# A transformer layer on eight cores: attention scores in four 64x64 tiles of the array instead of two of 64x128

## The chip, the cores and the metric

The kernel runs on all 8 cores of one Trainium2 chip as one program, each core on its own half of one sequence. The metric is the device time of the slowest core in microseconds; lower is better. The engines are named as in the profile: PE is TensorE's matmuls and PEld its weight loads, DVE is VectorE, ACT ScalarE, POOL GpSimd, SP SyncE.

## The reference, cut to what matters

One pre-norm layer on x of shape (4, 4096, 1024), with 16 heads of width 64:

```python
qkv = (layernorm(x) @ Wqkv + bqkv).reshape(B, S, 3, H, D)      # D = 64
q, k, v = ...                                                   # rope on q and k
scores = jnp.einsum('bhqd,bhkd->bhqk', q, k) / jnp.sqrt(D)
w = jax.nn.softmax(scores, axis=-1)
attn = jnp.einsum('bhqk,bhkd->bhqd', w, v)
out = attn @ Wo + bo                                            # then a second layernorm and residuals
x = x + ffn(layernorm(x))                                       # 1024 -> 4096, exact gelu, -> 1024
```

Each core computes 2048 query tokens of one sequence against all of its 4096 keys.

## The kernel before, in words

Everything is written by hand: each engine has one program, and all of them walk one list of events, `SCHED`, made by `schedule()`; semaphores tie the engines together. The work has three stages.

First a prologue: layer norm, transposes (L879) and the first projections (L933) with the whole array, 128 rows by 128 columns.

Then the attention stage. It has 32 blocks (a pair of heads p and 512 queries each) of 32 steps (128 keys each), 1024 steps in all. In step n PE computes the scores of both heads of the pair (event "S", L983): two matmuls of 64 rows (one head's width) by 128 columns (128 keys) with 512 queries streaming, one in rows 0 to 63 of the array (`lo`) and one in rows 64 to 127 (`hi`). They write the two halves of one of two score buffers in PSUM (`ps`, two banks each). ACT takes the exponential of the buffer (L1161) into one of eight slots of `ring`, and PE multiplies a slot with the values (event "PV", L1010, 64 rows by 65 columns, again lo and hi). S of step n waits until the exponential of step n-2 is done, by the semaphore `exp`; the exponential of step n waits for `scr`, which the last matmul of S raises.

Between S and PV, PE does other work in slices. Eight steps make a cycle (t = 0 to 7). In t = 0 to 5 a cycle may hold one "item": 32 matmuls of a projection, the output projection or the first FFN matrix (event "I", L943), cut in parts of 6, 6, 6, 6, 4 and 4 matmuls, all 64 rows by 128 columns, lo and hi in turn. PV is shared out so that each of the eight steps has the same number of matmuls: 2 in t = 0 to 3, 4 in t = 4 and 5, 8 in t = 6 and 7. With an item a step is thus 10 matmuls, five lo and hi pairs. Cycles 1 to 52 each hold a projection item, and 55 of the cycles 70 to 127 hold a later item (all but 73, 75 and 76): 107 cycles with an item. Cycles 53 to 69 and those three hold none. Two small events use other shapes: "G" (L956, 128 rows by 32 columns, one matmul with `gsel`, 36 times in the attention stage between the S and the PV of a t = 6 step, and 12 times in the prologue, most of them between two groups of L933), and "TT" (L867, transposes with the whole array, 12 times here).

Last comes the FFN's tail with the whole array (L1036, L1080), after the last score.

PE's order is fixed by `SCHED`; PE runs its matmuls in that order and waits on semaphores where the code says so. In the built program each matmul carries the tile of the array that it uses: S, PV and the items all use tiles of 64x128.

Of the kernel before, what the change touches and what calls it, by code (L numbers as in the profile page):

```python
# [13 lines left out]
S = 4096  # L14
# [111 lines left out]
def pv_steps(n):  # L126


    t = (n + 5) % 8
    first, many = n - (3, 4, 4, 5, 5, 6, 5, 6)[t], (1, 1, 2, 4)[t // 2]  # L130

    if t < 2 and first % KC == 0:
        many = 0
    if 2 <= t < 4 and first % KC == 1:
        first, many = first - 1, 2
    return [x for x in range(first, first + many) if 0 <= x < NSTEP], t % 2
# [159 lines left out]
def build_nc():  # L296
# [76 lines left out]
    with (  # L373
# [30 lines left out]
        def ln_tile(t):  # L404
            return ring[:, (t % 2) * DM:(t % 2) * DM + DM]
# [10 lines left out]
        q_t, ao_t, pvc = qao[:, 0:1024], qao[0:64, 1024:2048], pvcb[0:65, :]  # L416
# [62 lines left out]
        def banks(i):  # L479
            b = (0, 2, 6)[i % 3] if i < ENDS[0] else 6 if i < INSIDE else 2 * (i % 2)  # L480
            return ps[:, b * 512:b * 512 + 512], ps[:, b * 512 + 512:b * 512 + 1024]
# [12 lines left out]
        def its_before(it, par):  # L494

            return (it - par) // 2 + 1 if it >= par else 0
# [347 lines left out]
        def _(tensor):  # L844


            lo, hi = slice(0, 64), slice(64, 128)
# [17 lines left out]
            def transposes(u, bank):  # L865
                for dc in range(NDC):
                    last = tensor.transpose(  # L867
                        bank[:, dc * 128:(dc + 1) * 128],
                        ln3_tile(u)[:, dc * 128:(dc + 1) * 128], ident_b[:, :])
                last.then_inc(sb.h("trw"), 1)  # L870
            for kind, i, k in SCHED:
                if kind == "T":
# [5 lines left out]
                    for dc in range(NDC):  # L878
                        last = tensor.transpose(  # L879
                            tr_b[:, dc * 128:(dc + 1) * 128],  # L880
                            ln_tile(i)[:, dc * 128:(dc + 1) * 128], ident_b[:, :])
                    last.then_inc(sb.h("tr"), 1)
                if kind == "I":
# [39 lines left out]
                    if k == 9:  # L923
                        for y in range(2):
                            for dc in range(NDC):
                                lhs, rhs = lhs_rhs(slice(0, 128), dc, y)
                                last = tensor.matmul(
                                    banks(i)[y], lhs, rhs,
                                    start=(dc == 0), stop=(dc == NDC - 1))
                    elif i < ENDS[0]:  # L930
                        for dc in range(NDC):
                            lhs, rhs = lhs_rhs(slice(0, 128), dc, k)
                            last = tensor.matmul(  # L933
                                banks(i)[k], lhs, rhs,
                                start=(dc == 0), stop=(dc == NDC - 1))
                    else:
                        if k >= 1:
                            tensor.wait_ge(sb.h("part"), 5 * (i - ENDS[0]) + k)
                        for dc in PART_DC[k]:
                            for y in range(2):  # L940
                                half = (lo, hi)[(y + k) % 2]
                                lhs, rhs = lhs_rhs(half, dc, y)
                                last = tensor.matmul(  # L943
                                    banks(i)[y], lhs, rhs,
                                    start=(dc == 0 and k == 0),
                                    stop=(dc == NDC - 1 and k == 5),
                                    tile_position=(half.start, 0))
# [4 lines left out]
                elif kind == "G":  # L952
                    tensor.wait_ge(sb.h("sqs"), i + 1)
                    if i >= 1:
                        tensor.wait_ge(sb.h("nmax"), i)
                    tensor.matmul(  # L956
                        nsq_b, gsel[:, :], sq_s[:, (i % 2) * 512:(i % 2) * 512 + 512],
                        start=True, stop=True, tile_position=(0, 96),
                    ).then_inc(sb.h("nsq"), 1)
                elif kind == "N":  # L960
                    tensor.wait_ge(sb.h("nbr"), i + 1)
                    tensor.wait_ge(sb.h("evac"), N_AFTER[i])
                    tensor.matmul(
                        ps[:, 3072:3076], avg[96:128, :], nbr_t[96:128, 4 * i:4 * i + 4],
                        start=True, stop=True, tile_position=(96, 0),
                    ).then_inc(sb.h("nm"), 1)
                    guards = i + 1
                elif kind == "S":
                    n = i
                    j, kc = divmod(n, KC)  # L970
                    p, qi = BLOCKS[j]
                    if kc == 0:
                        tensor.wait_ge(sb.h("qd%d" % (j % 2)), 16 * (j // 2 + 1))
                        if j == 0:
                            tensor.wait_ge(sb.h("evac"), ENDS[0])
                    if kc % 4 == 0 and j == FIRST[p // 2]:
                        it = ITS.index((0, p // 2, kc // 4))
                        tensor.wait_ge(sb.h("kq%d" % (it % 2)), 128 * its_before(it, it % 2))
                    if n >= 2:
                        tensor.wait_ge(sb.h("exp"), n - 1)  # L980
                    for hh, half in ((0, lo), (1, hi)):
                        b = (n % 2) * 1024 + hh * 512
                        last = tensor.matmul(  # L983
                            ps[:, b:b + 512],
                            k_fm[half, p * S + kc * 128:p * S + kc * 128 + 128],
                            q_t[half, (j % 2) * 512:(j % 2) * 512 + 512],
                            start=True, stop=True, tile_position=(half.start, 0))
                    last.then_inc(sb.h("scr"), 1)
                elif kind == "PV":
                    steps = pv_steps(i)[0]  # L990
                    j = steps[0] // KC
                    p = BLOCKS[j][0]
                    if k == 0:
                        tensor.wait_ge(sb.h("exp"), steps[-1] + 1)
                        if halves >= 1:
                            tensor.wait_ge(sb.h("pv"), halves)
                        if steps[0] % KC == 0:
                            if j >= 1:
                                tensor.wait_ge(sb.h("pvf"), j)
                            tensor.wait_ge(sb.h("evac"), LAST_V[p // 4] + 1)  # L1000
                        halves += 1
                    else:
                        tensor.wait_ge(sb.h("pva"), halves)
                    for n in steps:
                        kc = n % KC
                        for half in (lo, hi):
                            hh = (half.start // 64 + k) % 2
                            r0 = (n % RING) * 1024 + hh * 512
                            v0 = ((p * KC + kc) * 2 + hh) * 65
                            last = tensor.matmul(  # L1010
                                pv_b[hh][0:65, :],
                                v_tm[half, v0:v0 + 65], ring[half, r0:r0 + 512],
                                start=(kc == 0 and k == 0), stop=(kc == KC - 1 and k == 1),
                                tile_position=(half.start, 0))
                    last.then_inc(sb.h(("pva", "pv")[k]), 1)
                elif kind == "TT":

                    tensor.wait_ge(sb.h("l3"), i + 1)
                    tensor.wait_ge(sb.h("evac"), issued)
                    if i >= 1:  # L1020
                        tensor.wait_ge(sb.h("tvw"), i)
                    transposes(i, ps[:, 3072:3584].bitcast(BF16))
# [24 lines left out]
            for u in range(12, NTO):  # L1047
# [3 lines left out]
                for y in range(2):  # L1051
                    for dc in range(NDC):
                        lhs, rhs = o_lhs_rhs(slice(0, 128), u, dc, y)
                        last = tensor.matmul(
                            banks(i)[y], lhs, rhs, start=(dc == 0), stop=(dc == NDC - 1))
# [16 lines left out]
            for f in range(48, 64):  # L1072
# [3 lines left out]
                for y in range(2):  # L1076
                    for dc in range(NDC):
                        b = (2 * (f % 2) + y) * 512
                        lhs, rhs = f_lhs_rhs(slice(0, 128), f, dc, y)
                        last = tensor.matmul(  # L1080
                            ps[:, b:b + 512], lhs, rhs, start=(dc == 0), stop=(dc == NDC - 1))
# [114 lines left out]
        def _(vector):  # L1196
# [70 lines left out]
            for kind, i, k in SCHED:  # L1267
# [33 lines left out]
                if kind == "R" and k == 1:  # L1301
# [5 lines left out]
                        ALU.mult, ALU.mult).then_inc(sb.h("nb"), 1)  # L1307
                if kind == "I" and whole(i, k) and i >= NBASE:
                    what, _, arg = ITEMS[i]
                    vector.wait_ge(sb.h("item"), i + 1)  # L1310
                    if what == "O":
# [207 lines left out]
```

## Time and profile before

| | |
|---|---|
| median of the runs | 1762.73 us (2 runs, 1760.74 and 1764.72) |
| profiled execution, span of the slowest core (core 3) | 1763.4 us |
| all cores | 1731.2 to 1763.4 us |
| PE busy / ACT busy / DVE busy | 90% / 72% / 37% |
| attention stage (first to last exponential) | 163 to 1424 us of the span |

The profiled execution's own time is its span, 0.7 us above the median of the runs. In the attention stage PE and ACT work side by side on a ring of two score buffers, so what matters is the pace of the steps and which of the two engines the other waits for. Starts of instructions are to be read rather than busy times, since matmuls overlap: one lasts some 0.38 us from first to last record, and the next pair starts earlier than that.

### The profile page before, as it was taken

What the parts mean: (1) busy time and instruction counts of PE and PEld (TensorE: products, weight loads), DVE (VectorE), ACT (ScalarE), POOL (GpSimd) and SP (SyncE); (2) the same over time, 40 slices, a digit from 0 to 9 for tenths busy, and PEclk for the clock granted to TensorE, in tenths of its full rate; (3) what the DMA queues carried; (4) which work ended last, traced back from release to release, by engine and by line L of the source; (5) the groups of instructions that cost most, each with busy time, mean ns of one, the idle gap of its engine ahead of it and who ended that gap; (6) DMA issues with size and microseconds to landing.
All of it is one profiled execution on the core that took longest, in us unless ns stands there. A gap on an engine that the chain in (4) does not pass through costs nothing.

```text
span 1763.4 us, 35770 instructions; the slowest of 8 cores (1731.2 to 1763.4 us)
## 1 busy us (share of the span) xinstructions
PE 1581.3 (90%) x11876; PEld 791.2 (45%) x11876; DVE 645.0 (37%) x913; ACT 1268.4 (72%) x1288; POOL 451.4 (26%) x453
## 2 busy tenths in 40 slices
PE   2998999999999998588889999999898888999997
PEld 1443544454554553233445545554344433444443
DVE  3894666354433663000632353221531122501001
ACT  3564888898998888699789988998687743441220
POOL 0653344233211334003401430004323003122101
PEclk9998999999999999899999999999899999999999
DMA  9969546898622456702436534446445367594411
GB/s 224 288 213 217 158 148 137 113 148 135 133 86 62 125 151 94 161 17 67 101 87 167 159 114 118 131 138 208 138 133 190 121 210 256 187 312 167 143 49 72
DMA packets 127195, 259.09 MB, mean 147 GB/s; under 512 B 29104, under 2 KB 72240, under 8 KB 121776
## 3 DMA queue, kind: packets, MB, share of 16 engines
q0 software_dynamic: 48944, 116.41, 29.2%
q1 hardware_dynamic: 78080, 140.39, 25.7%
q8 instruction: 109, 1.79, 0.4%
q14 instruction: 62, 0.51, 0.1%
HBM read 214.52 MB, written 77.73 MB: 166 GB/s over the span
## 4 chain that ended last, share of the span: by engine, by line
PE 66%; DMA 12%; DVE 7%; ACT 7%; issue 5%; SPq 1%; POOL 1%; DVEq 0%; ACTq 0%; POOLq 0%
PE ps L943 19%; PE ps L1010 18%; PE ps L1036 11%; PE ps L983 9%; ACT ring L1161 6%; PE ps L1080 3%; PE ps L933 3%; DMA wbuf<-wv 2%; DMA wbuf<-w1b_s 2%; DMA den<-pvcb 1%; DMA recb<-rec_s 1%; DMA sq_s<-attn_s 1%; DMA rec_s<-rec 1%; SPq L769 1%; DMA csn<-pre_s 1%
## 5 line engine op out<-in xcount | busy, mean ns | idle before, releaser
L1161 ACT ACTIVATE ring<-ps,negB_t 128x1024 bf16<-128x1024 f32 x1024 | 1098.8, 1116 | 170.7 <-PE ps L983 154.6
L1010 PE MATMUL ps<-ring,v_tm 64*65 64x512 bf16 x4096 | 632.8, 383 | 33.0 <-DVE pvcb L1392 32.0
L983 PE MATMUL ps<-qao,k_fm 64*128 64x512 bf16 x2048 | 420.1, 384 | 37.7 <-ACT ring L1161 34.8
L1010 PEld LDWEIGHTS ps<-ring,v_tm 64*65 64x65 bf16 x4096 | 248.7, 108 | 260.2 <-issue 139.0
L943 PE MATMUL ps<-k_fm,wbuf 64*128 64x512 bf16 x1376 | 203.4, 387 | 23.5 <-DVE k_fm L1278 11.8
L983 PEld LDWEIGHTS ps<-qao,k_fm 64*128 64x128 bf16 x2048 | 127.0, 95 | 166.4 <-issue 100.2
L1316 DVE COPY csn<-ps 128x1024 f32<-128x1024 f32 x48 | 58.8, 1225 | 306.9 <-PE ps L943 290.0
L642 POOL TENSOR_TENSOR sq_t<-stg 128x512 bf16<-128x512 bf16 x48 | 50.5, 1051 | 298.4 <-DVE stg L1222 295.4
L943 PEld LDWEIGHTS ps<-k_fm,wbuf 64*128 64x128 bf16 x1376 | 81.2, 95 | 97.5 <-issue 63.4
L512 POOL DMA_DIRECT2D wbuf<-w1b_s x48 | 25.9, 541 | 383.2 <-PE ps L943 347.4
L1209 DVE TENSOR_SCALAR rope_t<-ps,bkq_s 128x512 f32<-128x512 f32 x36 | 27.2, 755 | 166.3 <-PE ps L943 166.3
L1411 DVE TENSOR_TENSOR pvcb<-ps,pvcb 128x1024 f32<-128x1024 f32 x8 | 9.8, 1222 | 212.2 <-PE ps L1036 190.2
L943 PE MATMUL ps<-k_fm,lnT 64*128 64x512 bf16 x512 | 74.6, 381 | 3.4 <-DVE negB_t L1383 3.4
L1392 DVE COPY pvcb<-ps 65x1024 f32<-65x1024 f32 x32 | 39.0, 1220 | 93.8 <-PE ps L1010 93.4
L1358 DVE TENSOR_TENSOR v_tm<-ps,bvb_s 128x512 bf16<-128x512 f32 x64 | 41.2, 688 | 55.2 <-PE ps L943 48.3
L1402 DVE TENSOR_TENSOR qao<-pvcb,recb 64x1024 bf16<-64x1024 f32 x32 | 41.5, 1296 | 52.9 <-DMA recb<-rec_s 52.7
L943 PE MATMUL ps<-lnT,wbuf 64*128 64x512 bf16 x384 | 57.8, 391 | 2.8 <-DVE negB_t L1383 2.8
L933 PE MATMUL ps<-wbuf,lnT 128*128 128x512 bf16 x256 | 59.6, 379 | 0.3 <-DMA wbuf<-wv 0.3
L943 PE MATMUL ps<-lnT,k_fm 64*128 64x512 bf16 x384 | 54.9, 376 | 4.8 <-DVE v_tm L1358 4.8
L648 POOL TENSOR_TENSOR sq_s<-sq_t 128x512 bf16<-128x512 bf16 x48 | 55.3, 1152 | 9.7 <-POOL sq_t L643 9.4
L643 POOL TENSOR_TENSOR sq_t<-stg 128x512 bf16<-128x512 bf16 x48 | 55.5, 1156 | 0.0
L879 PE MATMUL ps<-ident_b,ring 128*128 128x128 bf16 x256 | 21.3, 231 | 33.8 <-ACT ring L1106 20.7
(169 smaller groups left out, 1755.8 us busy)
## 6 DMA issues: line engine op xcount, KB each, us to landing
wbuf<-w1b_s POOLq DMA_DIRECT2D x48, 512.0 KB, 5.1
pre_s<-csn SPq DMA_DIRECT2D x48, 512.0 KB, 6.1
lnT<-ln_s POOLq DMA_DIRECT2D x20, 1024.0 KB, 6.8
k_fm<-pre_s SPq DMA_DIRECT2D x27, 512.0 KB, 6.6
k_fm<-x SPq DMA_DIRECT2D x24, 512.0 KB, 11.8
csn<-pre_s SPq DMA_DIRECT2D x21, 512.0 KB, 6.7
csn<-csk SPq DMA_DIRECT2D x32, 256.0 KB, 4.0
csn<-snk SPq DMA_DIRECT2D x32, 256.0 KB, 4.8
```

What stands on the lines that cost most here:

```text
L642: gpsimd.tensor_mul(sq_t[:, 0:512], e, e).then_inc(sb.h("sqa"), 1)
L643: gpsimd.tensor_mul(sq_t[:, 512:1024], o, o).then_inc(sb.h("sqb"), 1)
L648: gpsimd.tensor_add(sq_s[:, (it % 2) * 512:(it % 2) * 512 + 512], sq_t[:, 0:512], sq_t[:, 512:1024]).then_inc(sb.h("sqs"), 1)
L933: last = tensor.matmul(banks(i)[k], lhs, rhs, start=(dc == 0), stop=(dc == NDC - 1))
L943: last = tensor.matmul(banks(i)[y], lhs, rhs, start=(dc == 0 and k == 0), stop=(dc == NDC - 1 and k == 5), tile_position=(half.start, 0))
L983: last = tensor.matmul(ps[:, b:b + 512], k_fm[half, p * S + kc * 128:p * S + kc * 128 + 128], q_t[half, (j % 2) * 512:(j % 2) * 512 + 512] ...
L1010: last = tensor.matmul(pv_b[hh][0:65, :], v_tm[half, v0:v0 + 65], ring[half, r0:r0 + 512], start=(kc == 0 and k == 0), stop=(kc == KC - 1 ...
L1036: last = tensor.matmul(ps[:, b:b + 512], h1_at(q, hc)[:, tok:tok + 128], w2_at(hc)[:, h * 512:(h + 1) * 512], start=(hc == 0), stop=(hc == ...
L1080: last = tensor.matmul(ps[:, b:b + 512], lhs, rhs, start=(dc == 0), stop=(dc == NDC - 1))
L1161: scalar.activation(ring[:, (n % RING) * 1024:(n % RING) * 1024 + 1024], ps[:, b:b + 1024], AF.Exp, bias=negB_t[:, p:p + 1], scale=0.125). ...
L1316: vector.tensor_copy(csn[:, (arg % 2) * 1024:(arg % 2) * 1024 + 1024], pair(i),).then_inc(sb.h("evac"), 1)
L1402: vector.tensor_tensor(ao_t, pvc[0:64, :], recb[0:64, :], ALU.mult).then_inc(sb.h("ao"), 1)
```

## The change

A step's scores are computed by four matmuls in place of two. Each takes 64 of the 128 keys and uses a tile of 64 rows by 64 columns of the array: (lo, columns 0 to 63), (hi, columns 0 to 63), (lo, columns 64 to 127), (hi, columns 64 to 127). Each still streams 512 queries, and each writes 64 partitions of the PSUM bank that held the whole result before. The semaphore is raised by the last of the four. Nothing else is changed: PV, the items and the small events keep their tiles, and the built program carries 4096 matmuls of tile 64x64 where 2048 of 64x128 were.

```diff
-                    for hh, half in ((0, lo), (1, hi)):
-                        b = (n % 2) * 1024 + hh * 512
-                        last = tensor.matmul(
-                            ps[:, b:b + 512],
-                            k_fm[half, p * S + kc * 128:p * S + kc * 128 + 128],
-                            q_t[half, (j % 2) * 512:(j % 2) * 512 + 512],
-                            start=True, stop=True, tile_position=(half.start, 0))
+                    for col in (0, 64):
+                        for hh, half in ((0, lo), (1, hi)):
+                            b = (n % 2) * 1024 + hh * 512
+                            k0 = p * S + kc * 128 + col
+                            last = tensor.matmul(
+                                ps[col:col + 64, b:b + 512],
+                                k_fm[half, k0:k0 + 64],
+                                q_t[half, (j % 2) * 512:(j % 2) * 512 + 512],
+                                start=True, stop=True, tile_position=(half.start, col))
                     last.then_inc(sb.h("scr"), 1)
```

On PE, in the part of a cycle with a projection item where a G stands between S and PV (`ring`, `v_tm`: PV; `qao`, `k_fm`: S; `lnT`, `wbuf`: item; `sq_s`, `gsel`: G), this is the order before:

```order
L1010 MATMUL ps<-ring,v_tm 65x512 x4
L983 MATMUL ps<-qao,k_fm 128x512 x2
L956 MATMUL ps<-sq_s,gsel 32x512
L1010 MATMUL ps<-ring,v_tm 65x512 x8
L983 MATMUL ps<-qao,k_fm 128x512 x2
L1010 MATMUL ps<-ring,v_tm 65x512 x8
L983 MATMUL ps<-qao,k_fm 128x512 x2
L943 MATMUL ps<-lnT,wbuf 128x512 x6
```

and this after:

```order
L1012 MATMUL ps<-ring,v_tm 65x512 x4
L985 MATMUL ps<-qao,k_fm 64x512 x4
L956 MATMUL ps<-sq_s,gsel 32x512
L1012 MATMUL ps<-ring,v_tm 65x512 x8
L985 MATMUL ps<-qao,k_fm 64x512 x4
L1012 MATMUL ps<-ring,v_tm 65x512 x8
L985 MATMUL ps<-qao,k_fm 64x512 x4
L943 MATMUL ps<-lnT,wbuf 128x512 x6
```

Nothing changes its place: S has four matmuls of 64 output partitions for two of 128, the line numbers behind it move by two, and everything around it stands where it stood. In the whole list of matmul events up to the end of the scores the tile's shape changed 126 times from one event to the next before, and changes 2092 times now.

## Rows read from the trace of the kernel before

**Rows 1.** The page: the span, and the clock by slices (tenths of full speed).

```profile
span 1763.4 us, 35770 instructions; the slowest of 8 cores (1731.2 to 1763.4 us)
...
PEclk9998999999999999899999999999899999999999
```

**Rows 2.** Busy time by stretch: length, each engine's busy time (instructions), granted clock, DMA.

```profile
163.00:690.00 527.00, 498.67 (x4267) 260.56 (x4263) 268.44 (x399) 465.68 (x430) 167.87 (x180) 0.98 0.60 127
...
738.00:836.00 98.00, 78.78 (x580) 33.62 (x580) 8.13 (x10) 97.63 (x97) 15.71 (x12) 1.00 0.16 42
836.00:1424.00 588.00, 541.11 (x4662) 284.15 (x4658) 190.85 (x218) 512.67 (x517) 128.83 (x128) 0.97 0.47 141
```

**Rows 3.** Timeline of PE in a cycle with an item: start, length, instructions.

```profile
1147.05 0.41 PE L983 MATMUL ps<-qao,k_fm 64*128 64x512 bf16 x2
1147.27 0.84 PE L943 MATMUL ps<-k_fm,wbuf 64*128 64x512 bf16 x6
...
1148.13 0.41 PE L983 MATMUL ps<-qao,k_fm 64*128 64x512 bf16 x2
...
1152.45 0.41 PE L983 MATMUL ps<-qao,k_fm 64*128 64x512 bf16 x2
1152.79 1.05 PE L1010 MATMUL ps<-ring,v_tm 64*65 64x512 bf16 x8
...
1155.93 0.41 PE L983 MATMUL ps<-qao,k_fm 64*128 64x512 bf16 x2
```

**Rows 4.** Timeline of ACT in a cycle without an item.

```profile
753.07 9.29 ACT L1161 ACTIVATE ring<-ps,negB_t 128x1024 bf16<-128x1024 f32 x9
```

**Rows 5.** Timeline of PE in the same cycle; in brackets the wait and its releaser.

```profile
755.47 0.39 PE L983 MATMUL ps<-qao,k_fm 64*128 64x512 bf16 x2 [0.49 <-ACT ring L1161]
...
759.48 0.39 PE L983 MATMUL ps<-qao,k_fm 64*128 64x512 bf16 x2 [0.18 <-ACT ring L1161]
...
760.67 0.41 PE L983 MATMUL ps<-qao,k_fm 64*128 64x512 bf16 x2
```

**Rows 6.** Timeline of PE around a G in a t = 6 step.

```profile
603.81 0.41 PE L983 MATMUL ps<-qao,k_fm 64*128 64x512 bf16 x2
604.15 0.39 PE L956 MATMUL ps<-sq_s,gsel 128*32 128x512 bf16 x1
604.47 1.05 PE L1010 MATMUL ps<-ring,v_tm 64*65 64x512 bf16 x8
605.36 0.38 PE L983 MATMUL ps<-qao,k_fm 64*128 64x512 bf16 x2
```

**Rows 7.** Timeline of the weight loads around the same G.

```profile
603.60 0.12 PEld L983 LDWEIGHTS ps<-qao,k_fm 64*128 64x128 bf16 x2
604.15 0.09 PEld L956 LDWEIGHTS ps<-sq_s,gsel 128*32 128x32 bf16 x1 [0.42 <-issue]
```

**Rows 8.** Timeline of PE around a G in the prologue, where its neighbours use 128x128.

```profile
58.45 1.89 PE L933 MATMUL ps<-lnT,k_fm 128*128 128x512 bf16 x8
60.27 0.39 PE L956 MATMUL ps<-sq_s,gsel 128*32 128x512 bf16 x1
60.59 1.90 PE L933 MATMUL ps<-wbuf,lnT 128*128 128x512 bf16 x8
62.33 0.61 PE L879 MATMUL ps<-ident_b,ring 128*128 128x128 bf16 x8
```

**Rows 9.** The page's groups: weight loads of PV and of S, mean ns of one.

```profile
L1010 PEld LDWEIGHTS ps<-ring,v_tm 64*65 64x65 bf16 x4096 | 248.7, 108 | 260.2 <-issue 139.0
...
L983 PEld LDWEIGHTS ps<-qao,k_fm 64*128 64x128 bf16 x2048 | 127.0, 95 | 166.4 <-issue 100.2
```

**Rows 10.** What PE waited for from 163 to 1424 us: total, times, longest.

```profile
PE ps L983 <- ACT ring L1161: 34.8, 94, 1.2
PE ps L1010 <- DVE pvcb L1392: 32.0, 9, 16.0
PE ps L943 <- DVE k_fm L1278: 20.0, 10, 4.8
PE ps L943 <- DMA wbuf<-w1b_s: 11.7, 2, 6.2
```

## The prediction

> **What bounds the kernel now.** I read the share of busy time by stretch first [rows 2]. All scores lie in the attention stage, 163 to 1424 us, and it splits into two kinds of time. From 163 to 690 and from 836 to 1424 us PE is busy for 95% and 92% of the stretch; in between, from 738 to 836 us, ACT is busy for 97.63 of 98 us and PE is not. The first two are the stretches whose cycles hold an item, the last is one without. The page's clock by slices [rows 1] shows 0.8 or more throughout, so the clock is mostly full and the pace can be read from single cycles.
>
> Then the timeline of PE in a cycle with an item [rows 3]. From one S to the next, 1147.05 to 1148.13 us, five pairs of matmuls take 1.08 us: a pair (a lo and a hi matmul) starts every 0.216 us, though a matmul's own record lasts 0.38 us, and lo and hi run at the same time. Weight loads cost nothing in that chain; they lie beside the matmuls ahead of them. Eight steps take 1155.93 - 1147.05 = 8.88 us. Forty pairs at 0.216 explain 8.64 of it. The rest is in the steps t = 6 and 7, where PV follows S without an item between: 1152.45 to 1152.79 is 0.34 us for one pair, 0.12 more than a slot, because that PV waits until the PV before S is complete. Two such waits, 0.24 us, make the sum 8.88.
>
> In a cycle without an item [rows 4] nine exponentials last 9.29 us, so with one of about 1.12 us, they start every 1.02 us, 8.16 us per cycle. So ACT's floor is 8.16 us, and PE's 8.88 us in a cycle with an item lies above it. In 107 of the cycles PE is the bound and has nothing to spare; whatever is added to PE's chain there lengthens the stage at its full price. In the 20 others PE waits for ACT, 0.49 us before one S and 0.18 before another [rows 5], and an addition is covered up to about that.
>
> **The change part by part.** The same number of products is computed, by twice the matmuls. The question is what S takes with tiles of 64x64, and what it does to its neighbours, which keep 64x128.
>
> *The four matmuls.* If all four tiles run at once, S still takes one slot of 0.216 us; if the tiles of the two column halves take turns, it takes two. No row shows tiles beside each other in columns. Tiles beside each other in rows do run at once [rows 3], which is the nearest row, so I take one slot, and keep two slots as a rival. The floor is one slot, as 512 queries stream through each tile either way; so there is no gain in this part. The Trainium skill, "TensorE: Matmul & The Clock Gate", Part 3, says that tiles of a packed array overlap with some 4 ns between starts; no row here shows it for columns, and by it the term is nothing too.
>
> *The change of shape.* The program already has 36 places in this stage where one matmul of another shape, G with 128x32, stands between S and PV [rows 6]. From the S ahead of G to the next S are six slots (S, G and four pairs of PV), 6 x 0.216 = 1.30 us; the rows show 605.36 - 603.81 = 1.55 us. So going into the other shape and back costs 0.25 us in all. How it comes about stands in the timeline of the weight loads [rows 7]: S's own weights were loaded while PV ran, but G's load starts at 604.15, together with its matmul, after PEld stood for 0.42 us. The array finishes what it has before it takes weights for the other shape. That excursion changes rows and columns at once. The prologue has one that changes columns alone, from 128x128 to 128x32 and back [rows 8]: from 58.45 to 62.33 us are 3.88 us for 8 + 1 + 8 = 17 slots, 3.67 us, so it costs 0.21 us. S with 64x64 between neighbours of 64x128 also changes columns alone. I take 0.23 us per step, between the two, with 0.21 and 0.25 as ends.
>
> This is the place where a rule speaks against the change. The Trainium skill, "TensorEngine Tiling (Array Packing)", Key Properties, says that changing the tiling mode, not just the tile, drains the engine. The trace agrees, with 0.21 to 0.25 us per excursion in the rows just named.
>
> *Sum over a cycle with an item.* Eight steps x 0.23 = 1.84 us. Not all is new: PV's wait in t = 6 and 7 (2 x 0.12 = 0.24 us) is a wait for an earlier PV to complete, and the drain into S now does the same ahead of S, so it disappears. Net 1.60 us, 8.88 to 10.48 us. In the 36 cycles with a G, the way from S into another shape was there already, but it also hid PV's wait already; the two are equal in size and I count these cycles as the others. 107 x 1.60 = 171 us; with 0.21 it is 154, with 0.25 it is 188.
>
> *Weight loads.* They were hidden; after a change of shape they are not, and the 0.09 us of G's load lies inside its excursion [rows 7], so one load per shape is in the price. What isn't in it is a second one: if the loads of the two column halves take turns, each step gets up to one load more, 0.095 to 0.108 us by the loads of S and PV [rows 9], 107 x 8 x 0.1 = 86 us at most. Lo and hi loads run at once (two in 0.12 us [rows 7]), so I take nothing and put the 86 into the range. A gain from smaller loads is excluded, because loads weren't on the path before.
>
> *Cycles without an item.* PE's heavy steps there are t = 6 and 7: 760.67 - 759.48 = 1.19 us against ACT's 1.02 [rows 4, 5]. They become 1.19 + 0.23 - 0.12 = 1.30 us each, so PE falls behind by 0.56 us over the two in place of 0.34; the slack before an S in the light steps is 0.18 to 0.49 us [rows 5]. Up to 0.2 us per cycle shows, times 20: 3 us, ends 0 and 10.
>
> *What comes back.* PE also stands for other reasons in this stage [rows 10]: 32.0 us for DVE's copy of a finished block (16 of them in one wait outside the cycles with items), 20.0 us for DVE in the items, 11.7 us for weights. With every cycle 1.6 us longer, DVE and the DMAs have more time for the same work, and of the 19 waits for DVE, 36 us beside the long one, each could shrink by about 0.8 us, half a cycle's gain. I take 15 us back, ends 0 and 45 (all DVE and weight waits but the 16 us).
>
> Outside the attention stage nothing changes. Sum: 171 + 3 - 15 = 159 us on the profiled 1763.4, that is 1922 us; the median of the runs is 0.7 us below the profiled execution, which changes nothing at this size. **Forecast: 1922 us**, 9% slower. Its ends: 1763 + 154 - 45 = 1872, and 1763 + 188 + 10 + 86 = 2047 us.
>
> **The rivals.** *No drain between 64x64 and 64x128.* The rows of the array are split alike in both, and no excursion in the trace is of just this kind; the array might hold a 64x64 and a 64x128 tile side by side. Then the four matmuls take the slot of the two, and nothing changes: 1763 us, the same. The kernel ends on this side of 2% (35 us) as soon as an excursion costs less than (35 + 26 us) / 856 steps = 0.07 us (26 us are the waits of PV that go), a third of what the rows show; the column-only excursion of the prologue [rows 8] speaks against it. 8%.
>
> *Column halves take turns.* S takes two slots, because both halves read the same rows of `q_t`. Each step gets 0.216 us more: 107 x 8 x 0.216 = 185 us; in cycles without an item the t = 6 and 7 steps reach 1.30 + 0.216 = 1.52 us, and some 0.6 us per cycle shows, 12 us. 1922 + 197 = 2119 us. For it: nothing in the trace shows tiles side by side in columns. Against: the halves of the rows do not take turns. 9%.
>
> *The clock falls.* With drains in every step the array stands for 1.84 of 10.48 us; if the granted clock fell to its lower level, 1.2 of 2.4 GHz, forty slots of 0.43 us would make 17 us and more of a cycle: 1922 + 107 x 8.6, near 2840 us. Against it, PE stood for ACT in most steps from 738 to 836 us [rows 5], and the granted clock there was 1.00 [rows 2]. 2%.
>
> **How the numbers follow.** Forecast with its bounds 80% (1872 to 2047 us, of which the dearer weight loads hold about 15), no drain 8%, turns 9%, clock 2%; the last 1% is for a gain that I can't name. The likeliest gives 1922. The three rivals together are about 2 in 10 and are left out, so the range is the forecast's own, widened to 1840 to 2060 since stalls could shrink more, and drains be cheaper or dearer with four loads, than their rows. A change under 2% of the time, 35 us, can hardly be told from none in this kernel. Slower by over 2%: 0.91; within: 0.08; faster: 0.01.
>
> **What the changed profile would show.** If I am right: S's matmuls start some 0.3 us after the last one ahead of them and PEld stands before S's loads; the four start within some 20 ns, and what follows S starts 0.32 us after it. Cycles with an item take 10.3 to 10.7 us at full clock, those without 8.2 to 8.4; ACT waits for S some 160 us more; prologue and tail keep their lengths. It is wrong if S's step-to-step distance stays 1.08 us (no drain), grows to 1.5 us (turns), or if the column halves' loads stand one after the other; the sum is also off if the waits for DVE and weights, and the clock after them, grow rather than shrink.

## The result, and the profile after

The changed kernel takes 1908.41 us (median of 2 runs, 1906.35 to 1910.48) against 1762.73: a ratio of 1.0831, with an interval of [1.0787, 1.0874]. It is slower by 8.3%; the forecast was 1922 us, in a range of 1840 to 2060.

The page of the profile after: the span, the exponential, and the matmuls and weight loads of S (out<-in, shape, count | busy us, mean ns | idle time before them and what ended it).

```profile
span 1908.9 us, 39823 instructions; the slowest of 8 cores (1877.5 to 1908.9 us)
...
L1163 ACT ACTIVATE ring<-ps,negB_t 128x1024 bf16<-128x1024 f32 x1024 | 1125.9, 1115 | 283.4 <-PE ps L985 282.0
...
L985 PE MATMUL ps<-qao,k_fm 64*64 64x512 bf16 x4096 | 424.9, 405 | 28.5 <-ACT ring L1163 22.7
...
L985 PEld LDWEIGHTS ps<-qao,k_fm 64*64 64x64 bf16 x4096 | 118.7, 103 | 443.8 <-issue 442.5
```

The same exponential on the page before:

```profile
L1161 ACT ACTIVATE ring<-ps,negB_t 128x1024 bf16<-128x1024 f32 x1024 | 1098.8, 1116 | 170.7 <-PE ps L983 154.6
```

A single exponential takes as long as before (1115 and 1116 ns); what ACT waits for S grew from 154.6 to 282.0 us. The loads of S now have 442.5 us of idle time ahead of them, against 100.2 us before [rows 9]. Busy time by stretch of the changed kernel (length, then each engine's busy time and instructions, granted clock, DMA share, GB/s):

```profile
163.00:745.00 582.00, 565.60 (x5046) 191.16 (x5047) 264.40 (x394) 465.62 (x419) 160.83 (x165) 0.99 0.52 114
807.00:902.00 95.00, 82.91 (x716) 27.35 (x712) 7.23 (x9) 91.84 (x90) 15.74 (x12) 1.00 0.16 40
910.00:1565.00 655.00, 623.35 (x5604) 213.61 (x5600) 193.58 (x218) 527.20 (x518) 128.20 (x128) 0.98 0.42 126
```

The first and the last are the stretches with items: 582 and 655 us where 527 and 588 were [rows 2]. PE's busy share is higher there, 97% and 95%, for the same products: a matmul's record lasts 0.38 to 0.41 us, so where the next one starts 0.31 or 0.34 us later in place of 0.216, the longer pace shows no gap on PE. The middle one lies in the cycles without items, and ACT, 97.63 of 98 us before, now works 91.84 of 95.

Now one cycle with an item on PE's timeline, to be read beside [rows 3]:

```profile
1276.80 0.41 PE L985 MATMUL ps<-qao,k_fm 64*64 64x512 bf16 x4
1277.14 0.82 PE L943 MATMUL ps<-k_fm,wbuf 64*128 64x512 bf16 x6
1277.80 0.38 PE L1012 MATMUL ps<-ring,v_tm 64*65 64x512 bf16 x2
1278.11 0.41 PE L985 MATMUL ps<-qao,k_fm 64*64 64x512 bf16 x4
...
1283.35 0.41 PE L985 MATMUL ps<-qao,k_fm 64*64 64x512 bf16 x4
1283.68 1.05 PE L1012 MATMUL ps<-ring,v_tm 64*65 64x512 bf16 x8
1284.67 0.41 PE L985 MATMUL ps<-qao,k_fm 64*64 64x512 bf16 x4
...
1287.30 0.41 PE L985 MATMUL ps<-qao,k_fm 64*64 64x512 bf16 x4
```

From S to S are 1278.11 - 1276.80 = 1.31 us where 1.08 were: the slots are the same, and 0.23 us are new. They stand on both sides of S: 0.31 us from the last PV pair to S and 0.34 from S to the item, in place of 0.216 each. The four matmuls of S together last 0.41 us, about as long as one (405 ns on the page), so they do run at once. From 1276.80 to 1287.30 the eight steps take 10.50 us, where 8.88 were. A step with t = 6 takes 1.32 us, no more than the others: PV's wait of 0.34 us behind S is still there in the rows (1283.35 to 1283.68), but now every step has it.

The weight loads of the same steps, to be read beside [rows 7]:

```profile
1277.58 0.11 PEld L1012 LDWEIGHTS ps<-ring,v_tm 64*65 64x65 bf16 x2
1278.10 0.11 PEld L985 LDWEIGHTS ps<-qao,k_fm 64*64 64x64 bf16 x4 [0.41 <-issue]
1278.44 0.33 PEld L943 LDWEIGHTS ps<-k_fm,wbuf 64*128 64x128 bf16 x6 [0.23 <-issue]
```

PV's loads start at 1277.58, while the item's matmuls still run. S's four loads, and the item's first ones, start together with their matmuls (1278.11, 1278.45), after PEld stood still: what G did 36 times [rows 6, 7], each S does now. The four loads take 0.11 us in all.

In a cycle without an item (PE with the t = 6 and 7 steps, then ACT), to be read beside [rows 4, 5]:

```profile
826.37 0.41 PE L985 MATMUL ps<-qao,k_fm 64*64 64x512 bf16 x4 [0.41 <-ACT ring L1163]
...
830.39 0.41 PE L985 MATMUL ps<-qao,k_fm 64*64 64x512 bf16 x4
830.73 1.05 PE L1012 MATMUL ps<-ring,v_tm 64*65 64x512 bf16 x8
831.71 0.41 PE L985 MATMUL ps<-qao,k_fm 64*64 64x512 bf16 x4
```
```profile
825.11 8.29 ACT L1163 ACTIVATE ring<-ps,negB_t 128x1024 bf16<-128x1024 f32 x8 [0.21 <-PE ps L985]
833.61 1.11 ACT L1163 ACTIVATE ring<-ps,negB_t 128x1024 bf16<-128x1024 f32 x1 [0.21 <-PE ps L985]
```

The heavy step takes 1.32 us for 1.19 before, and once per cycle ACT waits 0.21 us for S: 833.61 - 825.11 = 8.50 us for the eight, some 0.35 more than the 8.13 to 8.16 of most such cycles before.

What PE waited for from 165 to 1565 us, to be read beside [rows 10]:

```profile
PE ps L1012 <- DVE pvcb L1394: 26.2, 9, 14.5
PE ps L985 <- ACT ring L1163: 22.7, 55, 1.2
PE ps L943 <- DVE k_fm L1280: 18.8, 10, 4.6
...
PE ps L943 <- DMA wbuf<-w1b_s: 2.3, 2, 1.9
```

The waits shrank: for the copy of a finished block from 32.0 to 26.2 us, for weights from 11.7 to 2.3.

The account, with the two slowest cores (3 before, 6 after), the cycles added up by the starts of the exponentials: the 107 cycles with items took 1062.5 us and take 1194.6, +132; the cycles without items +6; prologue and tail +2.5 and +4.7, which is less than the cores of one kernel differ there among themselves. That is 145 us, the whole difference of the spans. At 1.62 us each, 107 cycles should have cost 173 us, so 41 came back in them. (A cycle that holds a G too took 9.20 us and takes 10.82, the same 1.62 more.)

### The profile page after: what moved, and what is told of

Same layout as the page of the kernel before. It is cut to its first block, busy times and chain, and to the rows that moved or that the text cites. A ratio compares the mean times of both kernels' runs of the same rounds, so it can differ in the third digit from the quotient of the medians.

```text
span 1908.9 us, 39823 instructions; the slowest of 8 cores (1877.5 to 1908.9 us)
## 1 busy us (share of the span) xinstructions
PE 1757.7 (92%) x13881; PEld 650.0 (34%) x13924; DVE 649.4 (34%) x913; ACT 1295.5 (68%) x1288; POOL 453.3 (24%) x453
## 4 chain that ended last, share of the span: by engine, by line
PE 75%; DMA 8%; DVE 8%; issue 4%; ACT 2%; POOL 1%; SPq 1%; DVEq 0%; ACTq 0%; POOLq 0%
PE ps L943 22%; PE ps L1012 21%; PE ps L985 15%; PE ps L1038 11%; PE ps L1082 3%; DMA wbuf<-wv 2%; ACT ring L1163 2%; DMA wbuf<-w1b_s 2%; PE ps L933 1%; DMA den<-pvcb 1%; DMA qao<-q_s 1%; PE ps L1056 1%; DMA rec_s<-rec 1%; DMA recb<-rec_s 1%; DVE pvcb L1394 1%
## 5 line engine op out<-in xcount | busy, mean ns | idle before, releaser
L1163 ACT ACTIVATE ring<-ps,negB_t 128x1024 bf16<-128x1024 f32 x1024 | 1125.9, 1115 | 283.4 <-PE ps L985 282.0
L1012 PE MATMUL ps<-ring,v_tm 64*65 64x512 bf16 x4096 | 614.1, 383 | 27.0 <-DVE pvcb L1394 26.2
L985 PE MATMUL ps<-qao,k_fm 64*64 64x512 bf16 x4096 | 424.9, 405 | 28.5 <-ACT ring L1163 22.7
L1012 PEld LDWEIGHTS ps<-ring,v_tm 64*65 64x65 bf16 x4096 | 203.3, 108 | 267.8 <-issue 119.4
L985 PEld LDWEIGHTS ps<-qao,k_fm 64*64 64x64 bf16 x4096 | 118.7, 103 | 443.8 <-issue 442.5
L943 PE MATMUL ps<-k_fm,wbuf 64*128 64x512 bf16 x1376 | 197.3, 386 | 14.0 <-DVE k_fm L1280 11.7
L943 PEld LDWEIGHTS ps<-k_fm,wbuf 64*128 64x128 bf16 x1376 | 47.0, 95 | 95.1 <-issue 75.6
```

The source lines that it names most:

```text
L943: last = tensor.matmul(banks(i)[y], lhs, rhs, start=(dc == 0 and k == 0), stop=(dc == NDC - 1 and k == 5), tile_position=(half.start, 0))
L985: last = tensor.matmul(ps[col:col + 64, b:b + 512], k_fm[half, k0:k0 + 64], q_t[half, (j % 2) * 512:(j % 2) * 512 + 512], start=True, stop ...
L1012: last = tensor.matmul(pv_b[hh][0:65, :], v_tm[half, v0:v0 + 65], ring[half, r0:r0 + 512], start=(kc == 0 and k == 0), stop=(kc == KC - 1 ...
L1163: scalar.activation(ring[:, (n % RING) * 1024:(n % RING) * 1024 + 1024], ps[:, b:b + 1024], AF.Exp, bias=negB_t[:, p:p + 1], scale=0.125). ...
```

## Experiments

The theory: what costs is each change of the tile's shape, 0.23 us for going in and out again, at its full price where PE is the bound. The rivals: the number of matmuls and loads; something dear in 64x64 tiles themselves; S's place on ScalarE's way; and, for the 41 us, a gain that only drains bring. All ratios are against the kernel before on the same chip. Times given with them are the ratio times the median of before there (1763.9 us in the first four, 1761.54 in the last two).

### Four matmuls per step, all of 64x128

```diff
-                    for hh, half in ((0, lo), (1, hi)):
+                    for part in (0, 256):
+                        for hh, half in ((0, lo), (1, hi)):
...
-                            ps[:, b:b + 512],
+                                ps[:, b:b + 256],
...
-                            q_t[half, (j % 2) * 512:(j % 2) * 512 + 512],
+                                q_t[half, q0:q0 + 256],
```

> Scores by four matmuls per step as in the change, but all of tile 64x128: each takes the 128 keys and 256 of the 512 queries. Theory (the price is the change of shape, and only that): no step changes the tile's shape, two pairs of half the length take the one slot, and the time stays that of the kernel before, 1763 us, 1755 to 1790; a cycle with an item stays at 8.9 to 9.0 us. Rival (twice the matmuls and weight loads per step are what costs): near the changed kernel, 1860 to 1910 us, 10 us and more per cycle with an item.

Measured: ratio 1.0005 [0.9979, 1.0031], 1765 us. PE's timeline from one S to the next in a cycle with an item:

```profile
1222.10 0.41 PE L985 MATMUL ps<-qao,k_fm 64*128 64x256 bf16 x4
1222.32 0.84 PE L943 MATMUL ps<-lnT,sq_t 64*128 64x512 bf16 x6
1222.97 0.41 PE L1012 MATMUL ps<-ring,v_tm 64*65 64x512 bf16 x2
1223.18 0.41 PE L985 MATMUL ps<-qao,k_fm 64*128 64x256 bf16 x4
```

The step is 1.08 us again, and S to the item 0.22. Four matmuls and four loads in place of two cost nothing as long as they keep the shape of their neighbours.

### Scores twice, in the shape of before

```diff
-                    for hh, half in ((0, lo), (1, hi)):
+                    for again in range(2):
+                        for hh, half in ((0, lo), (1, hi)):
```

> Scores computed twice over in each step, both times with two matmuls of 64x128 (the second writes the same result again): an addition to PE of about the same size as the change's, without any change of shape. Theory (PE is the bound in cycles with an item, any 0.2 us per step costs its price, and part of it comes back because waits for VectorE and weights shrink when every cycle is longer): 8 x 0.216 - 0.24 = 1.49 us per cycle with an item, 10.4 us; 107 x 1.49 = 159, some 6 in cycles without an item, and 30 to 35 back: 1896 us, 1885 to 1910. Rival (what came back in the changed kernel is particular to the drains, as a smoother order of the matmuls): nothing back, 1925 us and above.

Measured: ratio 1.0789 [1.0751, 1.0828], 1903 us. Two S of its timeline:

```profile
1221.00 0.61 PE L984 MATMUL ps<-qao,k_fm 64*128 64x512 bf16 x4
...
1222.29 0.61 PE L984 MATMUL ps<-qao,k_fm 64*128 64x512 bf16 x4
```

A step takes 1.29 us, and a cycle 10.36 (eight steps by the exponentials), 1.48 more than before; one without an item takes 8.65, 0.50 more. 107 x 1.48 + 20 x 0.50 = 168 us, of which 139 are seen in the whole time: some 29 us come back here without a single new change of shape. So what comes back belongs to the longer cycles, not to the change of shape.

### Scores and items by 64x64

```diff
-                                last = tensor.matmul(
-                                    banks(i)[y], lhs, rhs,
+                                for col in (0, 64):
+                                    last = tensor.matmul(
+                                        banks(i)[y][col:col + 64, :],
+                                        lhs[:, col:col + 64], rhs,
...
-                                    tile_position=(half.start, 0))
+                                        tile_position=(half.start, col))
```

on top of the changed kernel.

> The changed kernel, and the items of the attention stage by 64x64 tiles too, 64 matmuls an item for 32; PV stays 64x128. A step still changes shape twice (into S, and into PV behind the item). Theory (price per change of shape): as the changed kernel, 1908 us, 1895 to 1925, and 10.5 us per cycle with an item. Rival (a 64x64 matmul or its weight load is dear in itself): the items have four times as many of them as the scores, so a cycle grows by several us more: 2050 us and above.

Measured: ratio 1.088 [1.0831, 1.0928], 1919 us; the interval overlaps that of the changed kernel, [1.0787, 1.0874]. PE's timeline, and the weight loads of the same step:

```profile
1222.51 0.41 PE L987 MATMUL ps<-qao,k_fm 64*64 64x512 bf16 x4
1222.75 0.82 PE L944 MATMUL ps<-k_fm,wbuf 64*64 64x512 bf16 x12
1223.50 0.62 PE L1014 MATMUL ps<-ring,v_tm 64*65 64x512 bf16 x4
1224.05 0.41 PE L987 MATMUL ps<-qao,k_fm 64*64 64x512 bf16 x4
```
```profile
1222.51 0.11 PEld L987 LDWEIGHTS ps<-qao,k_fm 64*64 64x64 bf16 x4 [0.41 <-issue]
1222.54 0.55 PEld L944 LDWEIGHTS ps<-k_fm,wbuf 64*64 64x64 bf16 x12
1223.49 0.14 PEld L1014 LDWEIGHTS ps<-ring,v_tm 64*65 64x65 bf16 x4 [0.41 <-issue]
```

The wait has moved. S to the item, now of one shape, is 0.24 us, and the item's loads start at 1222.54 while S runs, with no idle time ahead of them. The wait stands ahead of PV instead. Twelve matmuls of 64x64 take the three slots of six. The commonest cycle with an item takes 10.58 us (10.90 with a G), with as many changes of shape as in the changed kernel and 96 matmuls of 64x64 for its 32: their number doesn't set the price.

### Items alone by 64x64

The same edit of the items, on the kernel before.

> Scores as before (two of 64x128), the items alone by 64x64 tiles. Shape changes twice in the six steps of a cycle that hold a part of an item, not in the other two, and not in cycles without an item. Theory (0.23 us for two changes): 6 x 0.2325 = 1.40 us per cycle with an item, 10.28 us, the waits of PV in t = 6 and 7 stay, cycles without an item stay at 8.13 us; 107 x 1.40 = 149, about 30 back: 1882 us, 1865 to 1900. Rival (it is S whose place before the exponential makes the change dear, by latency on ScalarE's way): items alone cost little, under 1800 us.

Measured: ratio 1.0741 [1.0686, 1.0797], 1895 us.

```profile
1227.14 0.38 PE L985 MATMUL ps<-qao,k_fm 64*128 64x512 bf16 x2
1227.45 0.84 PE L944 MATMUL ps<-k_fm,wbuf 64*64 64x512 bf16 x12
1228.22 0.41 PE L1012 MATMUL ps<-ring,v_tm 64*65 64x512 bf16 x2
1228.46 0.38 PE L985 MATMUL ps<-qao,k_fm 64*128 64x512 bf16 x2
```

S to S is 1.32 us in the steps with a part of an item, with S to the item at 0.31 us; the cycle takes 10.34 us, 1.46 more than before, or 0.243 for each of six excursions where 0.2325 was expected. Cycles without an item stay at 8.14 us. So S is nothing special: the items, put in another shape between their neighbours, cost the same. The total is 13 us above the 1882 forecast for it: 7 of them are the dearer excursions, and of the whole time 25 rather than 30 us came back.

### Scores, items and PV by 64x64

Added to the edits of the scores and the items (PV without its 65th column, whose row of PSUM is set to 1 once, so the kernel leaves out the softmax denominators):

```diff
-                                pv_b[hh][0:65, :],
-                                v_tm[half, v0:v0 + 65], ring[half, r0:r0 + 512],
+                                pv_b[hh][0:64, :],
+                                v_tm[half, v0:v0 + 64], ring[half, r0:r0 + 512],
```

> Scores, items and PV of the attention stage all by 64x64 tiles. PV takes 64 of its 65 columns, so it leaves out the softmax denominators (their row of PSUM is set to 1 once). No step changes the tile's shape any more except around G and the transposes. Theory (price per change of shape, none for 64x64 itself): the time of the kernel before, 1763 us, 1750 to 1795, and 8.9 us per cycle with an item, with the waits of PV in t = 6 and 7 back at 0.34 us. Rival (64x64 tiles cost by themselves, by loads that are not taken ahead or by four matmuls in a slot): slower than the changed kernel, over 1910 us.

Measured: ratio 1.008 [1.0064, 1.0095], 1776 us.

```profile
1220.39 0.41 PE L1014 MATMUL ps<-ring,v_tm 64*64 64x512 bf16 x2
1220.60 0.41 PE L987 MATMUL ps<-qao,k_fm 64*64 64x512 bf16 x2
1220.94 0.62 PE L1014 MATMUL ps<-ring,v_tm 64*64 64x512 bf16 x4
1221.36 0.40 PE L987 MATMUL ps<-qao,k_fm 64*64 64x512 bf16 x2
1221.37 0.62 PE L1014 MATMUL ps<-ring,v_tm 64*64 64x512 bf16 x4
1221.80 0.41 PE L987 MATMUL ps<-qao,k_fm 64*64 64x512 bf16 x2
```

But for the small events, all matmuls of the stage are of the kind that the change brought in, and of the loss 0.8% of the time is left. The commonest cycle with an item takes 8.88 us again (9.20 with a G), and PV's wait behind S in t = 6 and 7 is back at 0.34 us (1220.60 to 1220.94). The interval of the 0.8% leaves out 1; some cycles take 9.3 us and more. What makes these longer is open.

### PV alone by 64x64

The same edit of PV, on the kernel before, again without the softmax denominators.

> Scores and items as before (64x128), PV alone by 64x64 tiles with 64 of its 65 columns, so without the softmax denominators as in the run beside it. Fewer 64x64 matmuls than there, but the shape changes into and out of PV in each step. Theory (price per change of shape): like the changed kernel, 16 changes in a cycle with an item, less the waits of PV, which the drain covers: 10.5 us per cycle with an item and 1908 us, 1890 to 1925. Rival (the number of 64x64 matmuls sets the price): between the kernel before and the run beside it.

Measured: ratio 1.0764 [1.0744, 1.0783], 1896 us.

```profile
1224.90 1.05 PE L1010 MATMUL ps<-ring,v_tm 64*64 64x512 bf16 x8
1225.89 0.39 PE L983 MATMUL ps<-qao,k_fm 64*128 64x512 bf16 x2
1226.21 1.05 PE L1010 MATMUL ps<-ring,v_tm 64*64 64x512 bf16 x8
1227.19 0.39 PE L983 MATMUL ps<-qao,k_fm 64*128 64x512 bf16 x2
```

A cycle with an item takes 10.43 us, one without 8.43, almost those of the changed kernel. This kernel has the fewest edits and loses 7.6%; the one before it has the same edit and two more, and loses 0.8%. Take the five runs that compute the scores once in the order of their ratios, 1.0005, 1.008, 1.0741, 1.0764 and 1.088: in a cycle with an item they change the shape 0, 0, 12, 16 and 16 times for S, PV and the items, but have 0, 128, 64, 32 and 96 matmuls of 64x64. The first number follows the time, the second doesn't.

## Why the prediction was right, and where its size was off

**The bound.** PE's chain was the bound in the 107 cycles with an item, and what was put into it came out at the end: 1.62 us more per cycle on PE, and the exponentials 1.62 us later.

**The four matmuls in one slot.** Right: 0.41 us for all four. The Trainium skill, "TensorE: Matmul & The Clock Gate", Part 3, expects starts some 4 ns apart; the trace agrees: in 1023 of the 1024 steps the four records start 3 to 4 ns apart, 10 ns in all.

**The change of shape.** Taken at 0.23 us from G's two kinds of place [rows 6, 8]; S to S grew by 0.23, and a cycle by 1.62 us for a forecast 1.60, with a G in it or without. That it is the change of shape and not the matmuls is shown by the first, fifth and sixth runs. The Trainium skill, "TensorEngine Tiling (Array Packing)", Key Properties, says that changing the mode drains the engine where changing the tile does not. The runs agree with both halves: 0.21 to 0.25 us per excursion for the first, and 0.22 to 0.24 us from S to an item of the same shape for the second. What the 0.23 us consist of is not shown: a load of the new shape starts together with its matmul and lasts some 0.1 us, and no run separates the wait for the array to empty from the load that is no longer hidden.

**The weight loads.** The 86 us kept for loads that take turns weren't needed: four loads take 0.11 us.

**PV's waits.** Right: the steps t = 6 and 7 take 1.32 us, no more than the others.

**Cycles without an item.** Forecast at up to 0.2 us each, 3 us in all; they took 0.35 and 6 us. The slack ahead of the two heavy steps was smaller than I took from [rows 5]: the exponentials themselves start every 1.00 us when none waits (I took 1.02 from a cycle that held the heavy steps), and the exponential of the S at 830.39 starts 0.71 us behind it, against 0.58 us where ACT stands and waits for S, which leaves 0.14 us of slack.

**What comes back.** This is the term that was mis-sized: 15 us, with 45 as the end, and 41 came. I had counted half a cycle's gain for each wait for DVE. (Two slips in it are small: without the long one there are 18 such waits and not 19, and the waits that the end names add up to 48 us and not 45.) In the stretches with items, waits other than for ACT fell from 66 to 43 us, 23 less. Of these 9.4 are the weights of the items (11.7 to 2.3), which I had in the end of the range and not in the estimate; 4.8 are a wait for v that vanished, which I had in neither; and 6.7 are the copies of finished blocks. Waits for ACT fell from 11 to 6.5 us there. And I had left the clock out of the sum. A stall of PE was in many places followed by a spell at the lower of the two clock levels, and such spells add up to 67 us before and 47 after in the stretches with items (0.98 and 0.97 mean before [rows 2], 0.99 and 0.98 after). At half the speed, 20 us less of it are worth some 10. 23 + 5 + 10 = 38 of the 41 us.

What a spell costs shows in four cycles of one kind. Before, each has a stall of 1.93 us; the two with a slow spell behind it take 13.2 us, the two without 11.53. After, each has a stall of 1.22 us and no spell, and all four take 12.23: the first two got shorter by 1.0 us, the others longer by 0.7. Of the 41 us, 33 lie in nine cycles that became shorter, each with a stall of at least 0.7 us before, and seven of them with a slow spell.

That it is the longer cycle that does it, and not the change of shape, is seen best over all eight cores. The cycles with items took 1050.0 us before (median of the cores), and take 1188.3 in the changed kernel, 1175.3 with the scores twice and 1173.3 with the items alone by 64x64; at 1.62, 1.48 and 1.46 us for each of the 107 it would be more by 35, 33 and 33 us. Time at the lower clock level in these cycles was 47.8 us before and is 25.6, 17.4 and 27.1 in these three, but 48.7 and 46.9 in the two runs that keep the length of the cycle. That the fewer stalls are the cause of the fewer slow spells is read from their order in the trace, not tested.

**Where luck helped.** The total is 14 us off where this one term is 26 off. The rest was made up by 2 us from the cycles with items, 3 from those without, and 7 from prologue and tail, which I had put at nothing and which differ so between cores of one kernel.

**ACT's waits.** Forecast 160 us more, measured 282.0 - 154.6 = 127. It is not the whole growth of the stage: all idle time of ACT ahead of the exponentials grew by 283.4 - 170.7 = 113 us, and their busy time by 1125.9 - 1098.8 = 27 us, since one that had to wait no longer overlaps the one ahead of it. The two make 140 us; from the first exponential to the last the stage grew by 138.

**The rivals.** No drain, turns and a falling clock are all out: S starts 0.31 us behind PV and not 0.216, its four matmuls last 0.41 us and not a slot more, and the granted clock in the stretches with items rose a little.

## What to carry to other kernels

Before giving a matmul a tile of another shape, count how often the shape changes in PE's order, not how many matmuls have which shape: each excursion cost 0.21 to 0.25 us here, as much as the 0.216 us slot of the work itself, and only cycles with slack on PE hid most of it. A row of a rare event in the trace (36 matmuls of another shape) gave that price before anything was changed. When a bound engine's steps get longer, look at its other waits and the slow clock behind them: a fifth to a quarter of the cost came back from there.

## What the runs showed that I had not expected

With all work in 64x64 tiles, matmuls no longer start in the order of the program, by the records of the trace. There, a t = 6 step has eight matmuls of PV and then four of S, but the trace has four of PV, two of S at 1221.36, the other four of PV at 1221.37, and two of S at 1221.80. The trace doesn't name a matmul's tile. It fits that PV uses the left half of the array alone, so that the right half takes up S while the left one is still at PV. It brought nothing there: with PV, S and the item the left half has five slots in every step as before, and the cycle takes 8.88 us. The Trainium skill, "TensorEngine Tiling (Array Packing)", Key Properties, says that tiles operate independently, and the order in this trace fits that.

A weight load got no shorter with fewer columns: 103 ns for 64x64, 108 for 64x65 and 95 for 64x128 [rows 9].
